# Top-k search decisions as per-side tensor_scalar operations, and a closing sum moved into the next batch

**Profiler page.** How to read it: one execution, slowest core, us unless ns; L and a number is a source line. 1 busy time by engine, 2 the same in 40 slices (tenths; PEclk the granted TensorE clock), 3 DMA queues, 4 the chain that set the end, 5 groups by cost and what they waited for, 6 DMA issues and landing times.

```text
span 2585.7 us, 35819 instructions
## 1 busy us (share of the span) xinstructions
PE 2088.5 (81%) x11770; PEld 1199.7 (46%) x11770; DVE 1824.5 (71%) x4258; ACT 711.1 (28%) x1451; POOL 835.0 (32%) x637
## 2 busy tenths in 40 slices
PE   1599798898998979989899898998947999900057
PEld 1255454454554545545455454554524555600033
DVE  6811499989899888998999987334683222287984
ACT  2211312223223232232322322332321111155720
POOL 6500122325244252252522522222251110174550
PEclk9899898899999989999999999998957999955558
DMA  5052553325233252242423322533400211200002
GB/s 210 12 189 90 172 135 109 98 62 148 68 85 109 75 139 57 68 149 66 133 67 72 114 77 74 197 131 100 143 8 17 81 49 65 81 6 0 1 0 102
DMA packets 136408, 230.07 MB, mean 89 GB/s; under 512 B 69250, under 2 KB 90242, under 8 KB 131458
## 3 DMA queue, kind: packets, MB, share of 16 engines
q1 hardware_dynamic: 130644, 214.86, 27.1%
q0 software_dynamic: 5616, 13.37, 1.9%
HBM read 191.89 MB, written 26.21 MB: 84 GB/s over the span
## 4 chain that ended last, share of the span: by engine, by line
PE 46%; DVE 26%; issue 16%; POOL 5%; ACT 3%; DMA 2%; DVEq 1%; ACTq 0%; POOLq 0%; SPq 0%
PE acc L1028 17%; PE acc L1183 8%; DVE over L1489 7%; PE acc L1069 6%; PE acc L1082 5%; DVE y L1396 3%; DVE passed L1493 3%; DVE acc_q L1369 3%; PE pvo L1156 2%; PE stp L1141 2%; POOL p L621 2%; POOL c L614 2%; DVE best L1450 1%; PE sco L1121 1%; DVE yt L1392 1%
## 5 line engine op out<-in xcount | busy, mean ns | idle before, releaser
L1028 PE MATMUL acc<-y,w 128*128 128x400 f16 x2784 | 508.9, 346 | 59.5 <-DVE y L1396 55.1
L1489 DVE TENSOR_SCALAR_CACHE_REDUCE over<-t,best 128x622 f16<-128x622 f32 x640 | 522.1, 853 | 1.6
L1069 PE MATMUL acc<-c,wkv 128*128 128x411 f16 x2304 | 445.7, 348 | 17.8 <-DMA c<-latent_split 14.8
L621 POOL TENSOR_TENSOR p<-p,p 128x400 f16<-128x400 f32 (+1 forms) x224 | 212.2, 947 | 741.6 <-ACT p L828 737.7
L1028 PEld LDWEIGHTS acc<-y,w 128*128 128x128 f16 x2784 | 277.0, 101 | 289.1 <-DVE y L1396 62.7
L1082 PE MATMUL acc<-wkv,c 128*128 128x384 f16 (+1 forms) x1920 | 338.2, 328 | 0.0
L1069 PEld LDWEIGHTS acc<-c,wkv 128*128 128x128 f16 x2304 | 227.9, 100 | 210.5 <-issue 42.7
L826 ACT ACTIVATE p<-stp 128x400 f32<-128x400 f32 (+1 forms) x224 | 112.6, 503 | 678.0 <-PE stp L1141 675.6
L614 POOL TENSOR_TENSOR c<-c,c 128x722 f16<-128x722 f32 x128 | 195.6, 1555 | 277.3 <-ACT c L819 276.9
L585 POOL TENSOR_TENSOR acc_s<-acc_s,x 128x800 f32<-128x800 f32 x64 | 137.1, 2142 | 424.7 <-DVE x L1701 274.4
L1082 PEld LDWEIGHTS acc<-wkv,c 128*128 128x128 f16 (+1 forms) x1920 | 186.2, 100 | 126.3 <-issue 14.4
(11 more groups left out here) (196 smaller groups left out, 2762.4 us busy)
## 6 DMA issues: line engine op xcount, KB each, us to landing
c<-ctx SPq DMA_DIRECT2D x128, 361.0 KB, 3.7
t<-ctx SPq DMA_DIRECT2D x57, 722.0 KB, 4.5
w_a<-wo SPq DMA_DIRECT2D x32, 768.0 KB, 4.3
w<-w SPq DMA_DIRECT2D x16, 1024.0 KB, 4.9
w<-wq SPq DMA_DIRECT2D x12, 1024.0 KB, 5.5
x<-x SPq DMA_DIRECT2D x5, 1600.0 KB, 12.1
latent_split<-y SPq DMA_DIRECT2D x2, 3200.0 KB, 14.2
c<-latent_split SPq DMA_DIRECT2D x16, 400.0 KB, 5.3
```

Of the source, the lines that this page charges most:

```text
L621: nc.gpsimd.tensor_tensor(p16[0:w, k % 4, 1, :], p32[0:w, k % 2, :], p16[0:w, k % 4, 0, :], ALU.subtract).then_inc(plo_done, 1)
L1028: mm = nc.tensor.matmul(acc[0:rows, bank + h, 0:NH_TOK], wb[:, l, j, :], rhs[:, r, j, half(h)], start=(j == 0 and l == 0 and r == 0), stop ...
L1069: mm = nc.tensor.matmul(acc[:, K_BANK[m] + h, 0:SH], wkv[:, l, j, m * P:(m + 1) * P], c16[:, r, j, half(h, SH)], start=(j == 0 and l == 0 ...
L1489: nc.vector.tensor_scalar(over[:, side, :], t32[:, 2 * (p % 3) + side, NQ:NC], lst[:, side, probe:probe + 1], None, ALU.is_gt, ALU.add, ac ...
```

**Old kernel.**

| | before |
|---|---|
| time, median of 3 runs | 2590.22 us (2589.42 to 2593.93) |
| profiled execution: time, span | 2587.3 us, 2585.7 us |
| TensorE busy | 2088.5 us, 81% |
| VectorE busy | 1824.5 us, 71%, 4258 instructions |
| ScalarE busy | 711.1 us, 28% |
| GpSimd busy | 835.0 us, 32% |
| mean granted TensorE clock | 0.899 of full |

**Task.**

```python
x = x + _L0_xattn_ref(_layernorm(x), ctx_4096, Wq, Wk, Wv, Wo)
x = x + _L0_ffn_ref(_layernorm(x), W, b, A, B, gate_w, gate_b)
x = x + _L1_xattn_ref(_layernorm(x), ctx_4096, conv_w, bn_gamma, bn_beta)
x = x + _L1_ffn_ref(_layernorm(x), A, B, Wr, br)

# in _L1_xattn_ref(x, channel_map = ctx_4096, ...)
cm = jnp.moveaxis(channel_map, 1, 2)
_, topk_idx = jax.lax.top_k(cm, k)          # k = 60, of 722 rows
mask = jnp.zeros((B, L, C), x.dtype).at[b_idx, l_idx, topk_idx].set(1.0)
...
```

**Patch.** The decisions of a level were scalar_tensor_tensor operations over both sides at once ([P, 2]). Now each side has a tensor_scalar of its own with a [P, 1] tile as the second scalar operand, four operations instead of two; the counts of semaphore steps follow. The arrays need and kept are doubled, one half for odd and one for even batches, and settle of a batch runs in slot k = 5 of the next batch (the sixth) rather than at the batch's end; that of the last batch runs in slot 0 of the closing pass.

```diff
--- before.py
+++ after.py
@@ -120,8 +120,8 @@
 
         (wkv, work, best, above, limit, least, passed, need, kept, bad), at = row(
             region_x, ("wkv", [P, 2, J, 2 * KD], F16), ("work", [P, 2, NQ], F32), ("best", [P, 2, 2, 32], F32),
-            ("above", [P, 2], F32), ("limit", [P, 2], F32), ("least", [P, 2], F32), ("passed", [P, 2], F32), ("need", [P, J], F32),
-            ("kept", [P, J], F32), ("bad", [P, J], F32))
+            ("above", [P, 2], F32), ("limit", [P, 2], F32), ("least", [P, 2], F32), ("passed", [P, 2], F32), ("need", [P, 2, J], F32),
+            ("kept", [P, 2, J], F32), ("bad", [P, J], F32))
         assert at <= region_y
         (c16,), _ = row(region_y, ("c16", [P, 2, J, NS], F16))
         (kT_even, kT_odd, k_stage, v16, q_even, q_odd, p32, p16, o32, o_stage, over, m_stage), at = row(
@@ -241,7 +241,7 @@
         N_F = N_OB + J
         N_L = N_F + J
 
-        SORT_STEPS, SEARCH_STEPS, LEVEL_STEPS = 10, 5, 7
+        SORT_STEPS, SEARCH_STEPS, LEVEL_STEPS = 10, 7, 9
         PAIR_STEPS = len(LEVELS) * LEVEL_STEPS + 2
         BATCH_STEPS = SORT_STEPS + J // 2 * PAIR_STEPS - SORT_STEPS
 
@@ -1468,7 +1468,7 @@
                         dve.sem_inc(dve_passed, 1)
                     sort_step(b, 0, n)
 
-            def level(b, p, k):
+            def level(b, odd, p, k):
 
 
 
@@ -1490,12 +1490,16 @@
                                             None, ALU.is_gt, ALU.add, accum_out=above[:, side:side + 1]).then_inc(topk_step, 1)
                 before = limit if k == 0 else least
                 steps_done(n0 + 2)
-                nc.vector.scalar_tensor_tensor(passed[:, :], above[:, :], float(probe), before[:, :], ALU.add, ALU.is_le)\
-                    .then_inc(topk_step, 1)
-                steps_done(n0 + 3)
-                nc.vector.scalar_tensor_tensor(need[:, 2 * p:2 * p + 2] if last else least[:, :], passed[:, :],
-                                               -float(half_size), before[:, :], ALU.mult, ALU.add).then_inc(topk_step, 1)
-
+                for side in range(2):
+                    one = slice(side, side + 1)
+                    nc.vector.tensor_scalar(passed[:, one], above[:, one], float(probe), before[:, one], ALU.add, ALU.is_le)\
+                        .then_inc(topk_step, 1)
+                steps_done(n0 + 4)
+                for side in range(2):
+                    one = slice(side, side + 1)
+                    after = need[:, odd, 2 * p + side:2 * p + side + 1] if last else least[:, one]
+                    nc.vector.tensor_scalar(after, passed[:, one], -float(half_size), before[:, one], ALU.mult, ALU.add)\
+                        .then_inc(topk_step, 1)
                 nc.vector.copy_predicated(
                     lst[:, :, 0:half_size], passed[:, :].bitcast(U32).unsqueeze(2).to_broadcast([P, 2, half_size]),
                     lst[:, :, half_size:2 * half_size]).then_inc(topk_step, 1)
@@ -1512,16 +1516,17 @@
                         j = 2 * p + side
                         nc.vector.tensor_scalar(m_stage[:, p // 2 % 2, j % 4, :], t32[:, 2 * (p % 3) + side, 0:NQ],
                                                 lst[:, side, 0:1], None, ALU.is_gt, ALU.add,
-                                                accum_out=kept[:, j:j + 1]).then_inc(topk_step, 1)
-
-            def settle(b):
+                                                accum_out=kept[:, odd, j:j + 1]).then_inc(topk_step, 1)
+
+            def settle(b, odd):
 
 
                 dve.wait_ge(topk_step, b * BATCH_STEPS + BATCH_STEPS)
-                nc.vector.scalar_tensor_tensor(need[:, :], need[:, :], -float(TOPK - 1), kept[:, :], ALU.add, ALU.add)\
+                nc.vector.scalar_tensor_tensor(need[:, odd, :], need[:, odd, :], -float(TOPK - 1), kept[:, odd, :],
+                                               ALU.add, ALU.add)\
                     .then_inc(bad_step, 1)
                 dve.wait_ge(bad_step, 2 * b + 1)
-                ins = nc.vector.scalar_tensor_tensor(bad[:, :], need[:, :], 0.0, bad[:, :], ALU.not_equal, ALU.add)
+                ins = nc.vector.scalar_tensor_tensor(bad[:, :], need[:, odd, :], 0.0, bad[:, :], ALU.not_equal, ALU.add)
                 ins.then_inc(bad_step, 1)
                 dve.wait_ge(bad_step, 2 * b + 2)
 
@@ -1582,7 +1587,7 @@
 
                     if b is not None:
                         for _ in range(count):
-                            level(b, *todo.pop(0))
+                            level(b, odd, *todo.pop(0))
 
                 if b is not None and at is None:
                     sort_first(b)
@@ -1605,6 +1610,8 @@
                         head_peak(b, PEAK_AT[r])
                         if r == 4:
                             negate_peaks(b, 0)
+                    if at is not None and k == (0 if b is None else 5):
+                        settle(at, 1 - odd)
                     if at is not None and k == 0:
                         value_lo(at, SC - 2)
                         value_lo(at, SC - 1)
@@ -1631,8 +1638,6 @@
                         nc.vector.tensor_reduce(mx[:, 0, 0:1], acc[:, 3, 0:J], AX.X, ALU.add).then_inc(bad_step, 1)
                         dve.wait_ge(bad_step, 2 * NB + 1)
                         nc.vector.tensor_scalar(flag[:, 0:1], mx[:, 0, 0:1], 0.5, None, ALU.is_gt).then_inc(flag_kept, 1)
-                if b is not None:
-                    settle(b)
 
 
             dve.wait_ge(acc_done, ACC2)
```

**Estimate beforehand.** TensorE and VectorE, both close to full, alternate on the path. Stall of 78 plus 20 to 30 us, less 18 us added, was said to leave 70 to 85, taken as 62 us: 2528 us, range 2490 to 2572.

**After the run.** The kernel now needs 2.2% more time.

| | before | after |
|---|---|---|
| time, median | 2589.82 us (2583.57 to 2593.93) | 2645.01 us (2643.12 to 2648.81) |
| span of the profiled execution | 2585.7 us | 2641.5 us |
| VectorE busy, instructions | 1824.5 us, 4258 | 1805.2 us, 4898 |
| TensorE busy | 2088.5 us | 2103.8 us |

After divided by before is 1.0216, with a 95% interval of 1.0200 to 1.0232: 55 us slower. VectorE is nevertheless busy for 19 us less. So the two traces have to say why less busy time took longer.

The account below looks back on a forecast made before the run.

Parts of the forecast that it names:

- The stall belongs to the two-tensor form against GpSimd, so the new form escapes it: VectorE's search decisions: two-tensor operations wait for GpSimd, scalar-per-partition ones do not; some 150 us of stall go.
- The stall on the decision line is 3% of the chain, 78 us, nearly all on the path, and 20 to 30 us more on the next line: Lines 1493 and 1496, search decisions: removing their stall on the path brings 78 us and some 20 to 30 us.
- The added operations cost 0.08 us of issue distance each, 0.16 us per level, 51 us in all: VectorE, 320 search levels: four operations for two add about 0.08 us each, 0.16 us a level, 51 us.
- VectorE becomes about 100 us lighter: VectorE's busy time: some 150 us of stall removed, 51 us of operations added, about 100 us less.
- The counts on the path stand for about 110 levels, whose added operations cost 18 us: Counting line 1489, 7% of the chain (181 us): about 110 levels on the path, their added operations costing 18 us.
- Moving the closing sum is worth 0 to 5 us: Closing sum of each batch: moving it touches 16 operations and gains 0 to 5 us.
- The rival named for the slower side: Search decisions: single-element tensor_scalar also waits for GpSimd, only added operations remain, 2608 us; slower by over 0.2%: 0.08.

**Why the prediction was wrong.**

The change replaces, on each level of the search, two two-tensor operations for both sides by four tensor_scalar operations, one for each side, and moves a closing sum. The prediction was 2528 us, faster; the kernel took 2645 us against 2590 us. Its account of the stall was right. The step that failed first is that nearly all of the stall on the decision lines lies on the path: it was to bring some 98 to 108 us, and at the boundaries of the batches, where most of it lies, it brought 8 us. The cost of the added operations was mis-sized besides: 18 us of it was to be paid, and 62 us was.

**The main cause.** Splitting each search decision into one operation per side makes every level of the search 0.35 us longer on VectorE (from the first decision to the copy 0.62 us, where it was 0.27 us), and in the stretch between the boundaries of the batches most of that length is on the path. A batch has 40 levels; seven of them, the last five and the first two, lie around its boundary with the next one, where GpSimd works off a train of subtractions (seven on the context and one on the probabilities, 11.5 us) and VectorE used to stand behind it. With the new form in the other 33 levels alone, the kernel took 2652.75 us, 2.4% over the kernel before: the whole slowdown. With the new form in those seven alone it took 2582.34 us, 0.3% under it. The length and not the form is what costs: with the old form in the 33 levels, but each of them 0.15 us longer, the kernel took 2599.55 us (ratio 1.0058, where it was 0.9970 without those 0.15 us). Some 40 us of added length cost some 23 us there, and 33 x 8 x 0.35 = 92 us cost 62 us here.

**"The stall belongs to the two-tensor form against GpSimd, so the new form escapes it": right.** None of the 512 decisions of the kind passed<-above,least took over 216 ns, where one of the old form had taken 11.87 us. The Trainium skill, SBUF — State Buffer, section "Who interferes with whom", states that a VectorE instruction with two SBUF inputs contends with a GpSimd instruction that reads SBUF, and that one with at most one such input, outside the 2-port modes, does not. By that rule, the trace agrees for both forms, and also for the predicated copy, which has two tensor inputs and stalled for up to 2.0 us in the kernel after. The size was right too: some 150 us of stall were forecast to go, and 154 us went (decisions busy for 256 us, of which 640 x 0.16 us were their own).

**"The stall on the decision line is 3% of the chain, 78 us, nearly all on the path, and 20 to 30 us more on the next line": the step that failed.** The means that the prediction gives for this line, 445 ns with 160 ns unhindered, make 64% of the 78 us stall, some 50 us. Its terms, 78 and 20 to 30 less 18 us, give 80 to 90 us and not the 70 to 85 us that it states. The larger miss is what that stall was worth. In the 33 us around GpSimd's issue of a load that each boundary has (the context values for the second pair of feature blocks; 25 us ahead of it to 8 us behind it), the decisions and copies took 17.0 us (mean of six batches). Only four levels lie there, so that over 15 us were stall, and after the change they took 5.8 us. When that stall went, at the boundary alone, VectorE waited for that load instead (50.6 us over 7 batches) and longer for score tiles (106.6 us, where it was 74.1), and the kernel gained 8 us, 0.3%. The chain of waits named the stalled instruction, since VectorE was busy in it; but a decision that stood for 11.87 us ended where the train of GpSimd's tensor operations beside it ended (at 1117.48 and 1117.46 us), and that train took 11.5 us before and after. At this boundary it was 8.04 us from GpSimd's issue of the load to TensorE's next score matmul before, and 7.97 us after. What was on the path is small: over seven boundaries this distance fell from 62.8 to 54.6 us (55.7 us with the new form at the boundary alone), and GpSimd no longer stood idle ahead of its store of the marks, as it had at three boundaries for 5.2 us together.

**"The added operations cost 0.08 us of issue distance each, 0.16 us per level, 51 us in all": the term that was mis-sized.** Each new operation takes 209 ns, against 160 ns of the old one, and a pair of them 0.34 us. That is 0.35 us per level and 112 us in all, more than twice the term. The Trainium skill, VectorE: DVE Perf Modes, section "The TRN2 errata — SBUF-src ops pay a fixed extra latency per instruction", says that operations with a source in SBUF pay a fixed extra latency each, so that many small ones pay it many times; the trace agrees in so far as 209 ns buy one element here. No run shows why the new form takes 49 ns more than the old one. The forecast that VectorE becomes about 100 us lighter failed by this term and by the copies: it became 19 us lighter, with 112 us added to the decisions and 28 us to the predicated copies, which now meet GpSimd in their place.

**"The counts on the path stand for about 110 levels, whose added operations cost 18 us": wrong in the same direction.** The six stretches between those windows of 33 us grew by 6.6 us each, with 7.3 us more VectorE work in each, while 12.6 us were added to their levels (36 of the 40 levels of a batch lie in one, 36 x 0.35 us). Their decisions and copies took 21.3 us before and 29.6 us after, so that about 4 us of stall went there. Some two thirds of what was added was paid with the new form in the 33 levels alone (62 of 92 us), where the prediction had 110 of 320 levels, about a third. That VectorE has some 13 us of idle time in each of these stretches did not help: it has it in slots where it waits for scores, and TensorE waits for it in others. Between 480 and 1480 us TensorE waited 27.6 us for the output scaling (8.8 before) and 12.8 us for the reciprocal of the sums (1.3 before); with the new form in the 33 levels alone it was 27.2 and 7.3 us.

**"Moving the closing sum is worth 0 to 5 us": right at its lower end.** Without that move the changed kernel took 2644.71 us, with it 2645.01 us.

**The rival named for the slower side** was that the new form stalls too, with 2608 us. The decisions do not stall, but the stall of which they were rid was worth so little that the time came out on this rival's side. It had 18 us for the added operations, and the kernel became 55 us slower.

**TensorE's clock has a share.** In the kernel after, TensorE was busy for 2.0 us more in each stretch between two boundaries, of the 6.6 us by which it grew, with the same matmuls at a lower mean granted clock (0.97 to 0.98 of 2.4 GHz in the six stretches, where it was 0.97 to 1.00 before); the other 4.7 us are idle time. With the new form in the 33 levels alone it was 1.9 of 7.3 us. Behind a 2.14 us wait for the reciprocal, for instance, the value projections of one batch had 0.89 in the kernel after (1128 to 1143 us) and 1.00 before (1094 to 1107.5 us). So slower matmuls make up some 30% of the growth. They came with the longer waits for VectorE; no run holds the clock fixed and changes the waits alone.

**What stays open.** With GpSimd issuing the store of the marks and the load earlier, the changed kernel took 2635.57 us, its runs 2618 to 2650 us, which can't be told from no effect. VectorE's wait for the load vanished, and predicated copies of up to 11.3 us appeared. So what exactly ends the boundary, GpSimd's context subtractions or the ScalarE and DMA work that feeds them, was not isolated.

**What to carry to other kernels.**

The busy time of an operation can hold a wait for another engine, and the chain of waits then names the operation that stands and not the one that it stands behind. Such a stall is worth only what the other engine's chain leaves free: here 3% of the chain and 0.3% of the time. Before counting it as a gain, look at when the other engine issues what is needed next, and measure from there to the waiting engine's next step. Price a replacement by the same operation in the same form: two operations with a scalar per partition took 0.34 us where one two-tensor operation took 0.16 us, and a search of 320 dependent levels pays that on each. If a form avoids a stall only in a few places, use it only there: at 7 of 40 levels this change was a gain of 0.3%, at all 40 a loss of 2.2%.

**What the runs showed of the hardware.**

- A tensor_scalar of one element per partition with a scalar per partition took 202 to 216 ns; a scalar_tensor_tensor of two elements took 160 ns when unhindered. Two such tensor_scalar in a row took 0.34 us.
- A stalled two-tensor decision was let through only when GpSimd's train of eight operations ended: it stood from 1105.61 to 1117.48 us, the train ran without a gap from 1105.94 to 1117.46 us. GpSimd was not slowed: the same train took 11.5 us with the stalled decision beside it and without.
- The stall goes to the next operation with two tensor inputs. The predicated copies took at most 1.55 us before, 2.02 us after, and 11.3 us when the wait for the load ahead of them was gone.
- An operation that raises its semaphore by two rather than by one started about 0.07 us later behind the one it waits for, 0.15 us on each level with two of them.
